# A macaron block (experts, Mamba scan, experts): scan inputs made before the sums, one tile of lag, and other statistics ahead of the second routing

**Trace summary.** The page is one execution under the profiler, slowest core; times in us unless marked ns, Lnnn a source line. Parts: engine busy times, 40 slices in busy tenths (PEclk is TensorE's granted clock), DMA queues, the critical chain, the costliest instruction groups (busy, mean ns, idle before and its releaser), DMA issues.

```text
span 430.6 us, 10184 instructions
## 1 busy us (share of the span) xinstructions
PE 391.0 (91%) x2668; PEld 306.7 (71%) x2669; DVE 294.9 (68%) x774; ACT 237.2 (55%) x626; POOL 276.5 (64%) x271
## 2 busy tenths in 40 slices
PE   8679999999999799999989989993799999999990
PEld 6349999999999344443533435672499999999990
DVE  4765655555556968979879979889655555555564
ACT  3635444444444459975958958139454444444430
POOL 2147777777734213896888879767477767777341
PEclk9869999999999999998999999998899999999996
DMA  7953111111233006644454545001221111112125
GB/s 255 382 194 91 51 47 43 51 49 45 45 119 93 19 0 191 202 146 145 149 146 144 162 141 153 2 2 49 68 57 46 51 43 46 46 44 43 43 101 195
DMA packets 21598, 41.97 MB, mean 97 GB/s; under 512 B 4605, under 2 KB 6148, under 8 KB 21312
## 3 DMA queue, kind: packets, MB, share of 16 engines
q1 hardware_dynamic: 16576, 32.29, 23.4%
q0 software_dynamic: 4992, 9.32, 7.9%
HBM read 34.12 MB, written 8.39 MB: 99 GB/s over the span
## 4 chain that ended last, share of the span: by engine, by line
PE 66%; DVE 10%; issue 8%; POOL 7%; DMA 4%; ACT 3%; POOLq 0%; DVEq 0%; SPq 0%; ACTq 0%
PE ps L1034 32%; PE ps L1059 15%; PE ps L1195 6%; POOL shared L617 5%; PE ps L1029 2%; PE ps L1104 2%; DMA xg<-xn_rows,get_i 1%; PE ps L1168 1%; DVE ring_space L1639 1%; DMA gate<-expert_rows 1%; PE ps L1175 1%; PE ps L958 1%; POOL xn L594 1%; PE ps L984 1%; DVE x L1556 1%
## 5 line engine op out<-in xcount | busy, mean ns | idle before, releaser
L1034 PE MATMUL ps<-xT,w_now 128*128 128x128 f32 x1248 | 152.6, 275 | 0.9 <-ACT xT L717 0.7
L1034 PEld LDWEIGHTS ps<-xT,w_now 128*128 128x128 f32 x1248 | 145.8, 192 | 1.7 <-ACT xT L717 1.1
L1515 DVE TENSOR_TENSOR hidden<-ps,hidden 128x256 f32<-128x256 f32 x156 | 59.0, 420 | 84.8 <-PE ps L1034 84.7
L565 POOL DMA_INDIRECT expert_rows<-ysb,put_i x78 | 80.3, 1030 | 48.2 <-DVE ysb L1523 25.7
L734 ACT ACTIVATE hidden<-ps 128x256 f32<-128x256 f32 x156 | 51.3, 381 | 105.7 <-PE ps L1034 105.6
L557 POOL DMA_INDIRECT xg<-xn_rows,get_i x78 | 80.6, 1033 | 41.9 <-issue 15.2
L1059 PE MATMUL ps<-w_down,hidden 128*128 x624 | 82.0, 275 | 0.0
L617 POOL TENSOR_TENSOR shared<-ring_space,w_now 128x512 f32<-128x512 f32 x48 | 60.5, 1270 | 29.4 <-DVE ring_space L1639 15.1
L1059 PEld LDWEIGHTS ps<-w_down,hidden 128*128 128x128 f32 x624 | 75.7, 192 | 0.0
L1195 PE MATMUL ps<-shared,consts 128*128 128x512 f32 x128 | 67.6, 633 | 6.1 <-POOL shared L617 6.0
L727 ACT COPY w_now<-w_gate_up 128x512 f32 x78 | 48.1, 620 | 6.4 <-issue 6.4
(11 more groups left out here) (197 smaller groups left out, 423.3 us busy)
## 6 DMA issues: line engine op xcount, KB each, us to landing
w_now<-c_rows SPq DMA_DIRECT2D x48, 256.0 KB, 3.3
w_gate_up<-in_experts SPq DMA_DIRECT2D x8, 512.0 KB, 8.9
shared<-c_rows SPq DMA_DIRECT2D x16, 256.0 KB, 3.6
xn_rows<-xn SPq DMA_DIRECT2D x8, 256.0 KB, 4.3
w_down<-in_experts SPq DMA_DIRECT2D x1, 2048.0 KB, 11.9
ring_space<-expert_rows SPq DMA_DIRECT2D x2, 1024.0 KB, 5.0
xg<-xn_rows,get_i POOLq DMA_INDIRECT x78, 2.7
expert_rows<-ysb,put_i POOLq DMA_INDIRECT x78, 2.3
```

What stands on the lines that cost most here:

```text
L565: pool.indirect_dma_start(out=y_dram[l], in_=ysb[:, t % RING, :], in_offset=None, out_offset=bass.IndirectOffsetOnAxis(ap=put_i[:, t:t + 1 ...
L1034: m = pe.matmul(ps[:, bank, f * P:(f + 1) * P], w_now[:, slot % W_SLOTS, first + f * P:first + (f + 1) * P], xT[:, slot % X_SLOTS, :], sta ...
L1515: dve.tensor_tensor(hact[:, slot % H_SLOTS, half], ps[:, UP_BANK[slot % 2], half], gelu[:, slot % 2, half], ALU.mult).then_inc(hact_done, 1)
```

**Starting point.**

| | before |
|---|---|
| time, median of 3 runs | 432.86 us (431.44 to 433.69) |
| profiled execution, own time / span | 432.42 us / 430.6 us |
| busy: PE, PEld | 391.0 us (91%), 306.7 us (71%) |
| busy: DVE, ACT, POOL | 294.9 us (68%), 237.2 us (55%), 276.5 us (64%) |
| moved by DMA | 41.97 MB, mean 97 GB/s |

**Computes.**

```python
def layernorm(x):                       # eps 1e-5, over the 128 columns
    return (x - x.mean(-1)) / sqrt(x.var(-1) + eps)

def ffn(x):                             # 8 experts, top 2, hidden width 512
    topw, sel = top_k(softmax(x @ gate_w.T), 2)
    combine = one_hot_sum(sel, topw / topw.sum(-1))
    gu = einsum('th,efh->etf', x, gate_up_w)
    gate, up = gu[..., :512], gu[..., 512:]
    out = einsum('etf,ehf->eth', up * gelu(gate), down_w)
    return einsum('eth,te->th', out, combine)

def mamba(x):                           # 16 states n for each of 128 columns d
    x_in, z = split(x @ W_in.T)
    gate = silu(conv4(x_in) + b_conv) * z
    delta = softplus(gate @ W_dt.T + b_dt)
    B, C = split(gate @ W_xproj.T)      # 16 columns each
    h[l] = exp(delta * A) * h[l-1] + delta * B * gate     # scan over 256 rows l
    y = sum_n(h * C) + x
    return (layernorm(y) * ln_gamma + ln_beta) @ W_out.T + b_out

x = x + 0.5 * ffn(layernorm(x))
x = x + mamba(layernorm(x))
out = x + 0.5 * ffn(layernorm(x))
```

**Modification.** Four things change. (1) The product with the down weights follows one tile behind instead of two. (2) In the scan, TensorE's list now puts, for each pair of states, the making of inputs for states n+4 and n+5 (n odd) ahead of the sums of n-1 and n; the first spread of B waits for one turned group less. (3) At the second routing ScalarE takes the row sums of groups 1 to 3 while it scales the output, so that its separate pass of sums is gone, and takes the squares of three groups instead of two; GpSimd makes the means from these sums and the statistics that are already there, between the additions, and takes one root for three groups; VectorE takes the statistics of group 0 alone, makes the second half of the index operand (before on ScalarE), and normalises the last group before the one-hot tables instead of after. (4) At the start of the Mamba stage two additions of VectorE stand behind the normalisations that they stood ahead of. The diff, without the assertions and the declarations of semaphores:

```diff
-TURN_AHEAD, DOWN_AFTER = 2, 2
+TURN_AHEAD, DOWN_AFTER = 2, 1
...
-ACT_GROUPS = (2, 3)
+ACT_GROUPS = (1, 2, 3)
...
     if isinstance(i, int) and i < DOWN_AFTER:
         return ()
-    if isinstance(i, int) and i == NT - 2:
-        return 2, 1
-    if isinstance(i, int) and i == NT - 1:
-        return 1,
     return DOWN_AFTER,
...
-            def negative_mean(i):
-
-                v = grp(ACT_GROUPS[i])
-                pool.wait_ge(sums_ready, i + 1)
-                pool.tensor_tensor(neg_mean[:, v], row_sum[:, v], mean_part[:, v], ALU.mult).then_inc(means_ready, 1)
-
-            def root_of_squares(i):
-
-                v = grp(ACT_GROUPS[i])
-                pool.wait_ge(squares_ready, i + 1)
-                pool.wait_ge(means_ready, i + 1)
+            def base_means():
+
+                pool.wait_ge(var_ready, 2 * GROUPS)
+                pool.wait_ge(constant_ready, 1)
+                chain(pool.tensor_tensor(neg_base[:], mv[:, :, 0], neg_one[:], ALU.mult))
+                chain(pool.tensor_tensor(neg_base[:], neg_base[:], constant_mean[:].to_broadcast([P, C]), ALU.add))
+
+            def negative_means(g, groups):
+
+                v = slice(g * GC, (g + groups) * GC)
+                pool.wait_ge(out_scaled_s, g + groups)
+                chain(pool.tensor_tensor(neg_mean[:, v], row_sum[:, v], mean_part[:, v], ALU.mult))
+                pool.tensor_tensor(neg_mean[:, v], neg_mean[:, v], neg_base[:, v], ALU.add).then_inc(means_ready, groups)
+
+            def roots_of_squares():
+
+                v = slice(ACT_GROUPS[0] * GC, C)
+                pool.wait_ge(squares_ready, len(ACT_GROUPS))
+                pool.wait_ge(means_ready, len(ACT_GROUPS))
                 chain(pool.tensor_scalar(row_var[:, v], row_square[:, v], 1.0 / D, EPS, ALU.mult, ALU.add))
-                pool.tensor_tensor(rstd[:, v], row_var[:, v], neg_half[:, v], ALU.pow).then_inc(rstd_ready, 1)
+                pool.tensor_tensor(rstd[:, v], row_var[:, v], neg_half[:, v], ALU.pow).then_inc(rstd_ready, len(ACT_GROUPS))
...
+
+                base_means()
...
@@ -636,16 +645,16 @@
             mamba()
             for g in range(GROUPS):
                 rsqrt_y(g)
-            for g in range(GROUPS):
-                add_output(g)
-            for i in range(len(ACT_GROUPS)):
-                negative_mean(i)
-            for g in range(GROUPS):
-                if g in ACT_GROUPS:
-                    root_of_squares(g - ACT_GROUPS[0])
-                else:
-                    rsqrt(2, g)
-                mean_shift(2, g)
+            add_output(0)
+            add_output(1)
+            negative_means(1, 2)
+            add_output(2)
+            negative_means(3, 1)
+            add_output(3)
+            rsqrt(2, 0)
+            mean_shift(2, 0)
+            roots_of_squares()
+            mean_shift(2, 1, 3)
             ffn(1)
...
+                    at = q * GC + c
                     i = nc.scalar.activation(out_scaled[:, q, c * P:(c + 1) * P], ps[:, 2 + q, c * P:(c + 1) * P],
-                                             ACT.Copy, scale=yrstd[:, q * GC + c:q * GC + c + 1])
+                                             ACT.Identity if q in ACT_GROUPS else ACT.Copy, scale=yrstd[:, at:at + 1],
+                                             accum_out=row_sum[:, at:at + 1] if q in ACT_GROUPS else None)
                 i.then_inc(out_scaled_s, 1)
-
-            def row_sums(i):
-
-                g = ACT_GROUPS[i]
-                act.wait_ge(out_added, g + 1)
-                for c in range(g * GC, (g + 1) * GC):
-                    m = nc.scalar.activation(scaled[:, i, c % GC, :], x[:, c, :], ACT.Identity, accum_out=row_sum[:, c:c + 1])
-                m.then_inc(sums_ready, 1)
 
             def row_squares(i):
 
                 g = ACT_GROUPS[i]
                 act.wait_ge(means_ready, i + 1)
+                act.wait_ge(out_added, g + 1)
+                scrap = (scaled[:, 0], scaled[:, 1], ut[:, 0])[i]
                 for c in range(g * GC, (g + 1) * GC):
-                    m = nc.scalar.activation(ut[:, i, c % GC, :], x[:, c, :], ACT.Square, bias=neg_mean[:, c:c + 1],
+                    m = nc.scalar.activation(scrap[:, c % GC, :], x[:, c, :], ACT.Square, bias=neg_mean[:, c:c + 1],
                                              accum_out=row_square[:, c:c + 1])
                 m.then_inc(squares_ready, 1)
...
                 nc.scalar.copy(out_gate[:], ps[:, SETUP_BANK[1], 0:2 * E]).then_inc(router_copied, 1)
+                act.wait_ge(setup_copied, 3)
+                nc.scalar.activation(beta_b[:], out_c[:], ACT.Identity, scale=-1.0 / D, accum_out=constant_mean[:]
+                                     ).then_inc(constant_ready, 1)
                 copy_turned(1, 1)
...
@@ -938,13 +946,9 @@
             for g in range(GROUPS):
                 scale_output(g)
             for i in range(len(ACT_GROUPS)):
-                row_sums(i)
-            for i in range(len(ACT_GROUPS)):
                 row_squares(i)
-            for g in range(GROUPS - 2):
+            for g in range(GROUPS - 1):
                 normalise(2, g)
-            row_ids(1)
-            normalise(2, GROUPS - 2)
             second_weight(1)
             ffn(1)
             last_copy(1)
...
                 def feed(q, n):
-                    if n % 2:
-                        fill_odd(q + (n + TURN_LAG) // N, (n + TURN_LAG) % N)
-                        spread_b(q + (n + B_LAG) // N, (n + B_LAG) % N)
+
+                    fill_odd(q + (n + TURN_LAG) // N, (n + TURN_LAG) % N)
+                    spread_b(q + (n + B_LAG) // N, (n + B_LAG) % N)
...
                 pe.wait_ge(bc_ready, 1)
+                pe.wait_ge(xnT_ready, 2 * GROUPS - 1)
+                spread_b(0, 0)
                 pe.wait_ge(xnT_ready, 2 * GROUPS)
-                spread_b(0, 0)
                 spread_b(0, 1, PREP_BANK)
...
-                for n in range(N):
-                    sum_states(0, n, True)
-                    prepare(0, n)
-                    feed(0, n)
-                for q in range(1, GROUPS - 1):
-                    for n in range(N):
-                        sum_states(q, n, False)
-                        prepare(q, n)
+                for q in range(GROUPS - 1):
+                    for n in range(1, N, 2):
                         feed(q, n)
+                        for m in (n - 1, n):
+                            sum_states(q, m, q == 0)
+                            prepare(q, m)
...
-                for n in range(N):
-                    if n == ROWS_FROM:
-                        pe.wait_ge(yT_ready, GROUPS - 1)
-                        pe.wait_ge(router_copied, 2)
-                    if ROWS_FROM <= n < ROWS_FROM + ROWS_STEPS:
-                        for i in range(C // ROWS_STEPS):
-                            m = old_rows((n - ROWS_FROM) * (C // ROWS_STEPS) + i)
-                        m.then_inc(rows_made, 1)
-                    if n == N - 3:
-                        pe.wait_ge(bx_ready, GROUPS * len(PLAIN))
-                        pe.wait_ge(u_copied, GROUPS)
-                        y_rows(0)
-                        y_rows(1)
-                        through_out_gate(0)
-                    sum_states(GROUPS - 1, n, False)
-                    if n % 2 and n + TURN_LAG < N:
+                for n in range(1, N, 2):
+                    if n + TURN_LAG < N:
                         fill_odd(GROUPS - 1, n + TURN_LAG)
-                    if n % 2 and n + B_LAG < N:
+                    if n + B_LAG < N:
                         spread_b(GROUPS - 1, n + B_LAG)
+                    for m in (n - 1, n):
+                        if m == ROWS_FROM:
+                            pe.wait_ge(yT_ready, GROUPS - 1)
+                            pe.wait_ge(router_copied, 2)
+                        if ROWS_FROM <= m < ROWS_FROM + ROWS_STEPS:
+                            for i in range(C // ROWS_STEPS):
+                                r = old_rows((m - ROWS_FROM) * (C // ROWS_STEPS) + i)
+                            r.then_inc(rows_made, 1)
+                        if m == N - 3:
+                            pe.wait_ge(bx_ready, GROUPS * len(PLAIN))
+                            pe.wait_ge(u_copied, GROUPS)
+                            y_rows(0)
+                            y_rows(1)
+                            through_out_gate(0)
+                        sum_states(GROUPS - 1, m, False)
...
                 if l:
                     output_statistics(0)
-                    output_statistics(1)
...
                 dve.tensor_tensor(ids_rhs[:, 0], in_tile[:], blocks(block_b, NT), ALU.mult)
+                if l:
+                    dve.tensor_scalar(ids_rhs[:, 1], in_tile[:], consts[:, K_P:K_P + 1], None, ALU.mult).then_inc(rows_ready, 1)
+                    normalise_last()
                 for g in range(GROUPS):
```

(19 more changed lines are left out.)

**Outcome.** The edit cost 2.7% of the run time.

The changed kernel takes 444.33 us (442.78 to 445.55), 1.0271 times the kernel before (95% interval 1.0227 to 1.0314): slower by some 12 us, where 427.0 us was predicted. The profiled execution took 443.96 us, with a span of 441.8 us against 430.6 us.

A forecast was written before the change was run, and what follows sets the result against it. It took TensorE as busy throughout the expert stages and VectorE as busiest in the scan (89.98 of 102 us). Gains 4.7 + 0.8 + 0.4 = 5.9 us, so 432.9 - 5.9 = 427.0 us, range 421.5 to 432.0 us.

The forecast's parts named there:

- The expert stages should give nothing: Expert stages: TensorE is busy throughout and a lag of one tile only reorders the down products, so no gain.
- The step that failed: Scan: feeding ahead of the sums takes out VectorE's wait for TensorE's spread of B, about half of 9.4 us, 4.7 us.
- The mechanism it named: Scan: the spread of B stands behind a sum waiting for GpSimd's product, so a late GpSimd holds back VectorE.
- the term of 4.7 us: Scan: gain from feeding ahead of the sums, about half of VectorE's 9.4 us wait for the spread of B.
- The strongest way to the other side: Scan: the spread blocks TensorE until VectorE frees its bank; sums come late, GpSimd waits for buffers, VectorE for GpSimd: 439 us.
- The price of 0.2 us on each pair: Scan: cost of the blocked spread and late sums on each of 32 pairs of states, 6.4 us, giving 439 us.
- The second routing: Second routing: dropping the pass of sums and joining three roots brings the first gather about 0.8 us forward.
- The reordered additions at the start of the Mamba stage: Start of the Mamba stage: VectorE's reordered additions may give another 0.4 us.

**Why the prediction was wrong.**

The main cause of the slowdown is the new order of TensorE's list in the scan: the kernel before with that order alone took 441.56 us, and the changed kernel with the old order put back 433.22 us, against 444.33 us changed and 432.4 us before. Two things in it cost time. The preparations of the next group of positions (the products for B, C and delta and the turning of u) moved behind the making of inputs, so that TensorE waited for ScalarE's scaled products (15.1 us) while ScalarE waited for the preparations (9.9, 9.7 and 7.9 us): a loop of waits. And TensorE's idle stretches brought its clock down (0.92 instead of 0.98 between 160 and 262 us; 1.00 when they were filled with products that nobody reads). With the preparations put ahead again and the first wait filled, the scan took 114.82 us; with four of the waits only filled 121.58 us; as changed 129.34 us. So the loop at the full clock is worth 121.58 - 114.82 = 6.8 us, and the clock on top of it 129.34 - 121.58 = 7.8 us. This split depends on which is removed first, as each feeds the other: with the preparations put ahead and the clock left to fall once, the scan took 116.43 us, so that the clock alone was worth only 1.6 us there.

Point by point:

- "The expert stages should give nothing": right. They took 111.05 and 109.80 us after 110.84 and 110.03. The end behind the second one, of which nothing was said, grew by 0.7 us.
- The step that failed: the prediction said that feeding ahead of the sums takes out VectorE's wait for TensorE's spread of B, counted as 4.7 us, with the scan shorter by that much. The scan grew by 10.3 us, from 119.00 to 129.34 us. The prediction looked at what the feed no longer waits for (GpSimd, by way of the sums) and not at what now waits for the feed: the preparations, which the diff moves with the sums, and behind them ScalarE, which the feed needs. ScalarE's load, 81.42 of 102 us in the scan before the change, was at hand and was not read. It also took TensorE's clock as given.
- The mechanism it named seems to exist. With the loop and the low clock removed, VectorE's wait for the spread was 3.5 us, against 10.1 us in the changed kernel with the old order put back, and the scan was 117.51 - 114.82 = 2.7 us shorter: by that, the term of 4.7 us had the right sign and nearly twice the size. That run also put the preparations ahead of the sums of their pair, so that not all of the 2.7 us need come from the feed.
- The strongest way to the other side, 439 us, named the place (the feed now blocks TensorE) but another chain: VectorE's bank, late sums, GpSimd's buffers. With the sums late and only the preparations early, GpSimd still waited 7.5 us for sums and the scan took 116.43 us; with the sums early and only the preparations late it took 125.09 us. So the preparations make the loss, and late sums by themselves none that the scan shows. The price of 0.2 us on each pair left out the clock.
- The second routing was to bring 0.8 us and cost 0.33 us (25.07 to 25.40 us from the last y to the first gather). Two costs were larger than the prediction allowed. The one root of 12 columns waits for the squares of all three groups and takes 2.85 us, where the three of 4 columns took 1.01, 1.00 and 1.44 us and ScalarE had other work meanwhile; and the scaling of 16 pieces, 12 of them now with their sums, took 5.2 us instead of 4.2 us. In the changed kernel ScalarE waits for that root, and the gather follows the store (timeline):

```profile
306.22 2.85 POOL L546 TENSOR_TENSOR rstd<-row_var,neg_half 128x12 f32<-128x12 f32 x1
...
309.46 3.19 ACT L676 ACTIVATE xn<-x,shift,rstd 128x128 f32<-128x128 f32 x8 [2.14 <-POOL shift L519]
...
316.83 1.15 POOL L564 DMA_INDIRECT xg<-xn_rows,get_i  x1 [7.40 <-DMA xn_rows<-xn]
```

- The reordered additions at the start of the Mamba stage were to bring 0.4 us; the stretch got 0.95 us shorter (22.33 to 21.38 us). The additions were not tried alone, without the other small parts of the change in that stretch.

What stays open: which preparation closes the loop was not tried one by one. In the later groups the clock fell to 0.86 around the waits of 1.7 us, and with these filled it was 1.00, though two waits of 1.3 us stood; they were not filled one at a time. Four runs with early sums and late preparations lie between 438.5 and 445.4 us, the longer two at a lower granted clock (0.951 and 0.954 instead of 0.961 and 0.969 over the span); where it fell in those two is not known.

**What to carry to other kernels.**

When an instruction list is reordered, ask of every instruction that moves back who waits for it, and not only what the one that moved forward no longer waits for; an engine that feeds the one at the head of the list closes a loop. Read TensorE's granted clock in the stretch, not over the span: here 7.8 of the 14.5 us between the scan as changed and the scan with both losses removed came back when four waits were filled and their causes left in place. Where a wait of TensorE can't be avoided, work that nobody reads, put into the wait, tells in one run about how much of a loss is the clock: filling four such waits brought 444.33 us to 435.97 us.

**What the runs showed of the hardware.**

TensorE's clock fell inside a stage in which the engine was busy for 90.02 of 102 us. In the changed kernel it idled from 169.00 to 171.18 us, and the granted clock was 0.50 from 170 to 176 us, the lower of its two levels, 1.2 and 2.4 GHz, and back at 1.00 from 177 us; with the waits filled it was 1.00 from 160 to 262 us. The fall does not come at a fixed point of the wait: with the new order alone TensorE idled 2.18 us as well, to 172.51 us, and the clock fell only behind it, to 0.50 from 174 us. The Trainium skill, "TensorE: Matmul & The Clock Gate", Part 1, says that the default state is throttled and that activity releases the throttle; the trace agrees, by these clocks. The same part puts the penalty of the ramp, told there of the warm-up, at under 1% of a typical kernel's span; this case is another, a clock that falls again in the middle of a kernel, and filling the waits alone was worth 444.33 - 435.97 = 8.4 us, 1.9%. The length of one idle stretch does not settle it either: the kernel before fell to 0.50 from 199 to 202 us with no idle stretch over 0.51 us in the 9 us ahead, and with the loop taken away and the first wait filled the clock stayed at 1.00 over the scan with idle stretches of up to 1.34 us.

One scatter of GpSimd at the end took 6.07 us in the changed kernel, where its neighbours took 0.99 and 0.98 us; it took 6.06 us in four of the experiments and 2.91 us in a fifth, all with the lag of one tile, and about 1 us in both kernels with the lag of two tiles. Timeline of the changed kernel, GpSimd, and beside it VectorE, which ran instructions with two inputs without a gap from 428.59 to 434.97 us:

```profile
427.09 0.99 POOL L572 DMA_INDIRECT expert_rows<-ysb,put_i  x1 [1.68 <-ACT ysb L747]
429.77 6.07 POOL L572 DMA_INDIRECT expert_rows<-ysb,put_i  x1 [1.69 <-ACT ysb L747]
436.14 0.98 POOL L572 DMA_INDIRECT expert_rows<-ysb,put_i  x1 [0.30 <-issue]
```

```profile
428.59 2.18 DVE L1495 SCALAR_TENSOR_TENSOR x<-ring_space,row_w,x 128x128 f32<-128x128 f32 x8
430.69 2.18 DVE L1559 SCALAR_TENSOR_TENSOR x<-ring_space,row_w,x 128x128 f32<-128x128 f32 x8
432.79 2.18 DVE L1559 SCALAR_TENSOR_TENSOR x<-gate,row_w,x 128x128 f32<-128x128 f32 x8
```

The scatter ends 0.9 us after VectorE's run does, and so do the four of 6.06 us; the one of 2.91 us ends in the middle of such a run, 2.4 us ahead of its end. The Trainium skill, "GPSIMD Engine Reference", 1. Specifications, says that GpSimd's SBUF interfaces are shared with VectorE and contended by instructions with two SBUF inputs; the five long scatters fit that, the sixth only in part, and no run took VectorE's run away, so it is not shown. The end of the kernel is 12.06 us long with it, 11.32 us before.
